# Second attention: maxima of two head pairs as four 64x64 matmuls, query operands filled by DMA

## The edit

A pair of maxima units is now formed together by four matmuls of 64 x 64, one for each head of two head pairs: the rows of a head (16 rows of ones or zeros and 48 of its parts) lie on one half of the partitions in `kst`, `qmx` and `qst`. A matmul of one column over all 128 rows stands in front of the four. Both banks must be free ahead of it. The distribution of units over the turns is another. The DMA of the queries writes each head's rows straight into `qmx`, whose other parts are zeroed once; two DMAs copy `qmx` to `qst` in place of the copy on VectorE, and the multiplication on GpSimd is gone. The key operands are loaded with six DMAs in place of three for each third. The rows that take off the maxima are 12 for each head of a pair in place of 24, with two multiplications in place of one.

```diff
@@ constants @@
-SR, MR = 6 * 2 * HD, 3 * NPAIR
+MR, QROWS = 3 * NPAIR // 2, 16
+K_ROWS = ((QROWS, 3), (QROWS + 24, 2), (QROWS + 40, 1))
@@ FirstKeys: the key operands, by head @@
-        self.kst = [sp.sb(f"kst{u}", [SR + MR, NPAIR, S], BF16) for u in range(2)]
+        self.kst = [sp.sb(f"kst{u}", [P, NPAIR, S], BF16) for u in range(2)]
...
+    def rows_of(self, dma, b, i, heads=(0, 1)):
+
+        for r in heads:
+            for row, n in K_ROWS:
+                at = 64 * r + row
+                dma(self.kst[b][at:at + HD * n, :, KT * i:KT * i + KT],
+                    self.kd[b, i][:, r, 0:n].rearrange("p c d k -> (c d) p k")).then_inc(self.s_kl[i], 16)
@@ attention: the order of units @@
-    MAXIMA = (1, 1, 1, 4, 4, 3, 4, 3, 3, 0, 0, 0)
+    MAXIMA = (2, 0, 2, 4, 4, 2, 4, 4, 2, 0, 0, 0)
     BANKS = 3
-    PLACE = 3
...
-                    units[j].insert(PLACE, ("values", j - VALUES))
+                    others = sum(kind != "max" for kind, _ in units[j])
+                    units[j].insert(others + 2, ("values", j - VALUES))
...
+        def freed_by_scalar(b, local):
+
+            last, now = ([kind for row in ring(c) for kind, _ in row] for c in (b - 1, b))
+            return (last + now)[len(last) + local] == "values"
@@ attention, sync @@
             def load_queries(b, u):
 
                 if has(b, 0, B):
-                    sync.wait_ge(s_qm, b + 1)
+                    sync.wait_ge(s_qs, 32 * (b + 1))
+                    sync.wait_ge(s_mp, b + 1)
                 for r in range(2):
-                    src = qd.rearrange("p c r d t -> (c r d) p t")[:, :, bass.ds((b + 2) * TP, T)]
-                    sync.dma_start(qraw[u][:, :, r, :], src).then_inc(s_ql[u], 16)
+                    dst = qmx[u][64 * r + QROWS:64 * r + 64, 0:QW].rearrange("q (p r t) -> q p r t", p=NPAIR, r=2)
+                    src = qd[:, r].rearrange("p c d t -> (c d) p t")[:, :, bass.ds((b + 2) * TP, T)]
+                    sync.dma_start(dst[:, :, r, :], src).then_inc(s_ql[u], 16)
+
+            def copy_queries(b, k, u, w):
+
+                if has(b, 1, B):
+                    sync.wait_ge(s_S, NCH * b)
+                sync.wait_ge(s_ql[w], 32 * (k + (1 + u)))
+                for r in range(2):
+                    rows = slice(64 * r + QROWS, 64 * r + 64)
+                    sync.dma_start(qst[w][rows, :], qmx[w][rows, 0:QW]).then_inc(s_qs, 16)
...
-                    for n, row in ((3, 0), (2, 48), (1, 80)):
-                        src = kd[u, i][:, 0:n].rearrange("p c r d k -> (c r d) p k")
-                        sync.dma_start(kst[u][row:row + 16 * n, :, KT * i:KT * i + KT], src).then_inc(s_kl[i], 16)
+                    early.rows_of(sync.dma_start, u, i)
@@ attention, tensor @@
-                    elif kind == "max":
-                        i, p = idx // NPAIR, idx % NPAIR
-                        if p == 0:
-                            pe.wait_ge(s_kl[i], 48 * (b + 2))
-                        if idx == 0:
-                            pe.wait_ge(s_qm, b + 2)
-                        last = nc.tensor.matmul(R[:, 0:KT], qmx[w][:, PW * p:PW * p + P],
-                                                kst[w][0:SR, p, KT * i:KT * i + KT], start=True, stop=True)
...
+                def form_maxima(even, odd):
+
+                    if freed_by_scalar(b, even.local - BANKS) or freed_by_scalar(b, odd.local - BANKS):
+                        even.free(pe)
+                    odd.free(pe)
+                    i, p = even.idx // NPAIR, even.idx % NPAIR
+                    if p == 0:
+                        pe.wait_ge(s_kl[i], 96 * (b + 2))
+                    if even.idx == 0:
+                        pe.wait_ge(s_ql[w], 32 * (k + (1 + u)))
+                        if isinstance(b, int) and b == -1:
+                            pe.wait_ge(s_ones, 64)
+                    nc.tensor.matmul(even.ps[:, 0:1], identb[:], identb[:, 0:1], start=True, stop=True)
+                    for n, unit in enumerate((even, odd)):
+                        for r in range(2):
+                            rows, at, cols = slice(64 * r, 64 * r + 64), 64 * (r ^ n), PW * (p + n) + T * r
+                            last = nc.tensor.matmul(unit.ps[at:at + 64, 0:KT], qmx[w][rows, cols:cols + 64],
+                                                    kst[w][rows, p + n, KT * i:KT * i + KT], start=True, stop=True)
+                        last.then_inc(s_full, 1)
@@ attention, vector @@
-                            v.reduce_max(mx[:, i, p:p + 1], R[0:PW, 0:KT], axis=AX_X).then_inc(freed, 1)
+                            at = NPAIR // 2 * (p % 2) + p // 2
+                            v.reduce_max(mx[:, i, at:at + 1], R[:, 0:KT], axis=AX_X).then_inc(freed, 1)
...
-                            rows = R[SR:SR + MR, 0:PW].unsqueeze(1).broadcast_to([MR, NPAIR, PW])
-                            v.tensor_tensor(qst[w][SR:SR + MR, :].rearrange("q (p t) -> q p t", p=NPAIR), rows,
-                                            own_pair[SR:SR + MR, :].rearrange("q (p t) -> q p t", p=NPAIR),
-                                            ALU.mult).then_inc(freed, 1)
+                            if has(b, 1, B):
+                                dve.wait_ge(s_S, NCH * b)
+                            for r in range(2):
+                                at = slice(64 * r, 64 * r + MR)
+                                placed, mine = (tile[at, :].rearrange("q (p r t) -> q p r t", r=2, t=PW)[:, :, r, :]
+                                                for tile in (qst[w], own_pair))
+                                rows = R[at, 0:PW].unsqueeze(1).broadcast_to([MR, NPAIR // 2, PW])
+                                last = v.tensor_tensor(placed, rows, mine, ALU.mult)
+                            last.then_inc(freed, 1)
...
-                    if j == 6 and has(b, -1, B - 2):
-                        if has(b, 1, B):
-                            dve.wait_ge(s_S, NCH * b)
-                        dve.wait_ge(s_qm, b + 2)
-                        v.tensor_copy(qst[w][0:SR, :], qmx[w][:, 0:QW]).then_inc(s_qs, 1)
@@ attention, gpsimd @@
+            for u in range(2):
+                fill.then(nc.gpsimd.memset(qmx[u][:], 0.0))
+                fill.then(nc.gpsimd.memset(qst[u][:], 0.0))
...
-                nc.gpsimd.tensor_tensor(qmx[u][:, 0:QW], qraw[u][:].rearrange("q p r t -> q (p r t)"), qmask[:], ALU.mult
-                                        ).then_inc(s_qm, 1)
```

More of the change, by code:

```diff
@@ L572, in gpsimd @@
             pool.wait_ge(self.s_kp[i], 6)
-        self.nc.gpsimd.memset(self.kst[0][SR:SR + MR, 0, :], 1.0).then_inc(self.s_one, 1)
+        for row in (0, 64):
+            self.nc.gpsimd.memset(self.kst[0][row:row + QROWS, 0, :], 1.0).then_inc(self.s_one, 1)
     def store(self, sync):
@@ L588, in stack @@
         if b and n % 2 == 0:
[L589 to L592, removed]
+            sync.wait_ge(self.s_kl[i], 96)
+        self.rows_of(sync.dma_start, b, i, (n % 2,))
     def fill_ones(self, sync):
-        sync.wait_ge(self.s_one, 1)
+        sync.wait_ge(self.s_one, 2)
         for u in range(2):
-            rest = self.kst[u][SR:SR + MR, 1 - u:NPAIR, :]
-            sync.dma_start(rest, self.kst[0][SR:SR + MR, 0:1, :].broadcast_to([MR, NPAIR - 1 + u, S])
-                           ).then_inc(self.s_ones, 16)
+            for row in (0, 64):
+                rest = self.kst[u][row:row + QROWS, 1 - u:NPAIR, :]
+                sync.dma_start(rest, self.kst[0][row:row + QROWS, 0:1, :].broadcast_to([QROWS, NPAIR - 1 + u, S])
+                               ).then_inc(self.s_ones, 16)
 def assign(nc, phase, tokens, rowmask, psL, experts_n, consts, bias, scale, take, put, weight, table, dest, d,
@@ L1102, in attention @@
         q32, qrest = sp.sb("q32", [P, NT * P]), sp.sb("qrest", [P, NT * P - 512])
-        qparts, mask32 = sp.sb("qparts", [P, 3, NT * P], BF16), sp.sb("mask32", [SR, QW])
-        s_mask, s_w, s_q, s_q32, s_B, s_qp, s_dve, s_bqs, s_fill, s_warm = (
-            sp.sem(n) for n in ("mask", "w", "q", "q32", "B", "qp", "dve", "bqs", "fill", "warm"))
+        qparts = sp.sb("qparts", [P, 3, NT * P], BF16)
+        s_q, s_q32, s_B, s_qp, s_dve, s_bqs, s_fill, s_warm = (
+            sp.sem(n) for n in ("q", "q32", "B", "qp", "dve", "bqs", "fill", "warm"))
         s_ones = early.s_ones
@@ L1111, in attention @@
         krest = sp.sb("krest", [P, NTH, KT])
[L1112 to L1116, removed]
+        qmx = [sp.sb(f"qmx{u}", [P, QW + 64 - T], BF16) for u in range(2)]
+        qst = [sp.sb(f"qst{u}", [P, QW], BF16) for u in range(2)]
+        mx, nmx, mrest = (sp.sb("mx", [P, NTH, NPAIR]), sp.sb("nmx", [P, 2, NPAIR // 2]),
+                          sp.sb("mrest", [P, 2, NPAIR // 2]))
+        mparts = sp.sb("mparts", [P, 2, 3, NPAIR // 2], BF16)
         sums = sp.sb("sums", [P, 2, 2, T])
@@ L1126, in attention @@
         s_free = [sp.sem(f"free{r}") for r in range(BANKS)]
-        s_full, s_qm, s_qs, s_mp, s_S, s_exp, s_PV, s_ou, s_rc, s_dm, s_set = (
```

(47 more changed lines are left out.)

31 lines of the change are left out of this document (14 added, 17 removed).

## What the kernel has to compute

```python
q = _split_heads(query_modal @ Wq.T + bq)
k = _split_heads(key_value_modal @ Wk.T + bk)
v = _split_heads(key_value_modal @ Wv.T + bv)
scale = HEAD_DIM ** (-0.5)
scores = jnp.einsum('bhnd,bhmd->bhnm', q, k) * scale
attn = jax.nn.softmax(scores, axis=-1)
x = jnp.einsum('bhnm,bhmd->bhnd', attn, v)
x = x.transpose(0, 2, 1, 3).reshape(query_modal.shape)
return x @ Wo.T + bo
```

## The kernel as it stood

| what | value |
|---|---|
| time, median of 3 runs | 1508.79 us (1508.2 to 1518.36) |
| profiled execution: its own time, span | 1514.83 us, 1513.1 us |
| PE busy | 1221.7 us (81%) |
| PEld (weight loads) busy | 778.8 us (51%) |
| DVE busy | 979.3 us (65%) |
| ACT busy | 630.2 us (42%) |
| POOL busy | 435.4 us (29%) |
| mean granted clock of PE | 0.92 |

### One profiled run, no edit

The page is one execution under the profiler, slowest core; times in us unless marked ns, Lnnn a source line. Parts: engine busy times, 40 slices in busy tenths (PEclk is TensorE's granted clock), DMA queues, the critical chain, the costliest instruction groups (busy, mean ns, idle before and its releaser), DMA issues. The chain is left out here.

```text
span 1513.1 us, 37808 instructions
## 1 busy us (share of the span) xinstructions
PE 1221.7 (81%) x13724; PEld 778.8 (51%) x13725; DVE 979.3 (65%) x2219; ACT 630.2 (42%) x1023; POOL 435.4 (29%) x376
## 2 busy tenths in 40 slices
PE   4788885596289789999999999999999999935883
PEld 3365553364145445555555555555555555633652
DVE  5365557321778657877878878778778788575333
ACT  2111114243225445555555555555555555631331
POOL 0000004575122224224233233242242332004662
PEclk9899996698569989999999999999999999957997
DMA  7588975597327977887787787788877877130113
GB/s 202 168 261 274 285 218 161 143 223 183 90 101 160 252 140 158 149 160 156 152 172 156 159 160 156 160 158 154 161 157 150 172 157 153 23 84 22 40 38 91
DMA packets 275677, 232.90 MB, mean 154 GB/s; under 512 B 64769, under 2 KB 260617, under 8 KB 275500
## 3 DMA queue, kind: packets, MB, share of 16 engines
q1 hardware_dynamic: 270332, 221.90, 64.8%
q0 software_dynamic: 4480, 8.01, 2.3%
q10 hardware_dynamic: 816, 2.36, 0.4%
HBM read 180.51 MB, written 51.81 MB: 154 GB/s over the span
## 5 line engine op out<-in xcount | busy, mean ns | idle before, releaser
L1489 DVE TENSOR_REDUCE at_mx<-at_psR 112x1 f32<-112x500 f32 x768 | 481.3, 671 | 45.1 <-PE at_psR L1312 22.8
L1412 ACT ACTIVATE at_prob<-at_psS 128x896 f32<-128x896 f32 (+1 forms) x384 | 352.1, 917 | 177.5 <-PE at_psS L1352 173.5
L1312 PE MATMUL at_psR<-all_kst,at_qmx 96*128 96x500 bf16 x768 | 264.8, 388 | 26.8 <-POOL at_qmx L1562 10.7
L1352 PE MATMUL at_psS<-at_qst,all_kst 120*128 120x112 bf16 (+1 forms) x3072 | 218.0, 214 | 8.5 <-DVE at_qst L1504 7.9
L1370 PE MATMUL at_psO<-at_prob,at_val 128*17 128x112 f32 x6144 | 222.9, 263 | 0.6 <-ACT at_prob L1412 0.5
L1352 PEld LDWEIGHTS at_psS<-at_qst,all_kst 120*128 120x128 bf16 (+1 forms) x3072 | 180.9, 100 | 59.0 <-issue 31.2
L1551 POOL TENSOR_TENSOR at_kparts<-at_krest,at_zeros 128x500 bf16<-128x500 f32 x90 | 112.1, 1246 | 335.2 <-DVE at_krest L1482 335.2
L1370 PEld LDWEIGHTS at_psO<-at_prob,at_val 128*17 128x17 f32 x6144 | 125.0, 97 | 125.5 <-issue 104.5
L1428 ACT COPY at_val<-at_psR 128x256 f32<-128x256 f32 (+2 forms) x224 | 73.3, 342 | 231.5 <-PE at_psR L1320 231.5
L1320 PE MATMUL at_psR<-all_c_wvT,at_ctxT 128*128 128x128 f32 (+1 forms) x768 | 124.4, 285 | 19.4 <-DVE at_mx L1489 18.6
L1320 PEld LDWEIGHTS at_psR<-all_c_wvT,at_ctxT 128*128 128x128 f32 (+1 forms) x768 | 101.6, 191 | 68.9 <-DVE at_mx L1489 65.4
(11 more groups left out here) (264 smaller groups left out, 1480.3 us busy)
## 6 DMA issues: line engine op xcount, KB each, us to landing
all_kst<-k_parts SPq DMA_DIRECT2D x96, 375.0 KB, 6.8
k_parts<-at_kparts SPq DMA_DIRECT2D x270, 125.0 KB
vi_side<-in_ctx SPq DMA_DIRECT2D x32, 768.0 KB, 7.3
vi_ctxT<-in_ctxT SPq DMA_DIRECT2D x16, 1500.0 KB, 10.2
all_kst<-k_parts SPq DMA_DIRECT2D x96, 250.0 KB, 7.5
at_ctxT<-in_ctxT SPq DMA_DIRECT2D x32, 750.0 KB, 5.2
all_kst<-k_parts SPq DMA_DIRECT2D x96, 125.0 KB, 8.2
ff_w<-in_L_w SPq DMA_DIRECT2D x32, 256.0 KB, 6.7
```

The source lines that it names most:

```text
L1312: last = nc.tensor.matmul(R[:, 0:KT], qmx[w][:, PW * p:PW * p + P], kst[w][0:SR, p, KT * i:KT * i + KT], start=True, stop=True)
L1352: last = nc.tensor.matmul(psS[0:n, j % 2, p // 4, PW * (p % 4):PW * (p % 4) + PW], kst[u][:, p, P * j:P * j + n], qst[u][:, PW * p:PW * p ...
L1412: nc.scalar.activation(prob[j % 2][0:n, :].rearrange("p (a q) -> p a q", a=2), psS[0:n, j % 2, :, 0:QW // 2], ACT.Exp).then_inc(s_exp, 1)
L1489: v.reduce_max(mx[:, i, p:p + 1], R[0:PW, 0:KT], axis=AX_X).then_inc(freed, 1)
```

## Expected

VectorE was taken to set the pace: waits of 3.3 and 0.2 us a round, less 1.2 (copy), 0.8 (idle time absorbed) and 0.3 (keys), gave +1.2 us a round, about +38 us: 1547 us, range 1503 to 1574.

## Timing with the edit

The kernel now needs 7.1% more time.

The changed kernel takes 1616.39 us (median, 1613.37 to 1625.77) against 1509.03 us before (four executions of each): a ratio of 1.071, 95% interval 1.067 to 1.075, or 107 us. The profiled executions have spans of 1616.5 and 1513.1 us.

| stretch | before, us | after, us | difference |
|---|---|---|---|
| up to the table load of ScalarE that opens the second attention | 399.75 | 416.86 | +17.1 |
| from there to the first maximum | 17.5 | 14.7 | -2.8 |
| first to last maximum (32 rounds) | 889.5 | 977.5 | +88.0 |
| from the last maximum to the end | 206.3 | 207.4 | +1.1 |

A forecast was written before the change was run, and what follows sets the result against it.

The forecast's parts named there:

- the first mechanism: Second attention's maxima: a pair needs two of three banks at once, so VectorE runs out of work, five places a round.
- The wait itself: VectorE ahead of pairs of maxima: five waits of 0.65 us a round, 3.3 us, and a partial sixth of 0.2 us.
- The offsets: Savings per round set against the wait: 1.2 us for VectorE's query copy, 0.3 us for shorter TensorE work among the keys.
- shorter work among the keys: TensorE's work among the keys in each round of the second attention gets shorter, saving 0.3 us a round.
- DMA has slack: Operand loads: DMA carries them with more, smaller issues but has slack; no cost was entered in the sum.
- The rival on record: Second attention: TensorE's freed time readies pairs early, VectorE hardly waits, the copy's 1.17 us comes off; about 1473 us; faster: 0.17.

## Review

### Why the prediction was wrong

The forecast was a kernel slower by 38 us (1547 us, at most 1574); measured were 1616 us. The direction and the first mechanism were right, the size was not.

**Main cause.** A pair of maxima waits until two of three PSUM banks are free, and VectorE, which frees them, then has nothing to read until the pair is formed. With that wait and the new order in the kernel before, and nothing else, it takes 1578.5 us; with the order alone 1517.3 us: the wait costs 61 us of the 107. In the changed kernel the idle time of VectorE ahead of the maxima grew by 77 us, where the rounds grew by 88 us. The other way round agrees: the changed kernel with one full-array matmul for each maximum, each behind its own bank and in the old order, takes 1552.1 us, 64 us less. That edit also takes away the quarters and their one-column matmuls, so the 64 us aren't the wait's alone.

**The wait itself: right.** The prediction read a round trip of 0.65 us from the chain behind the maxima and counted five a round and a small one, 3.5 us in all, of which 0.8 us were idle time that was there already. The gaps measured 0.60 to 0.61 us, 199 waits or 6 a round. VectorE's idle time ahead of the maxima that a pair ended is 114.0 us, 3.6 us a round, and all its idle time ahead of them rose from 45.1 to 122.2 us, 2.4 us a round. With the old matmuls and the same wait the gaps are 0.48 to 0.55 us and come to 97.6 us.

**The offsets: the step that failed by most.** The sum took 1.2 us a round off for the copy on VectorE and 0.3 us for shorter work among the keys, 48 us in all. Neither showed. The kernel before with only the new order and the wait has steady rounds of 29.6 to 29.8 us; the changed kernel, without the copy and with less work for TensorE, has steady rounds of 30.3 us, not shorter ones. Of the 0.6 us between them, 0.5 us is the longer round trip: VectorE idles 114.0 us for a pair in place of 97.6 us, and the one-column matmul starts 0.11 us ahead of the quarters.

The copy had been read from one round (1173 ns). Over all rounds its mean was 901 ns, and with the new order and the wait 385 ns; in the round that was read it ran beside GpSimd's multiplication. The two multiplications behind the maxima take 2 x 0.62 us where the one took 1.10 us. And VectorE, which the prediction took to set the pace, was the less busy engine: 472 of 600 us in the kernel before, against 556 us for TensorE. TensorE's own work on the maxima fell by 1.2 us a round, where the prediction estimated 2 us.

Among the keys, the first three turns of a round went from 8.0 to 9.8 us, as the keys and the values wait for the readers of units three places ahead. The new order does that alone (9.7 us), but where each unit waits for its own bank the other nine turns fall from 19.8 to 18.1 us and make it good; with the wait for both banks they stay at 20.1 us, and at 20.6 us in the changed kernel.

Without these two offsets the prediction's sum would be 2.7 us a round or about 86 us, and the rounds grew by 88 us. That is an agreement of numbers; that no part of the 88 us is the loads' is not shown.

**"DMA has slack": the second step that failed.** The prediction passed over the loads in one sentence and gave them nothing in the sum. Each third of the key operands is now six DMAs of 24, 24, 16, 16, 8 and 8 rows in place of three of 48, 32 and 16. Splitting them so in the kernel before, alone, made it 1645 us, 132 us slower, part of it at a lower clock of TensorE (0.93 in the window from 630 to 1230 us). With the new order and the wait for both banks, and the old matmuls and query path, it made 1644 us, 65 us more than without the split.

The changed kernel doesn't pay that in its rounds. They are steady, the clock in that window is 1.00, and TensorE waited 0.7 us in it for the context, against 2.3 us before and 55.3 us with the split alone. It takes 1616 us where the kernel with order, wait and split takes 1644 us; what in the rest of the change makes the loads cheaper is open. Where it does pay is ahead of the attention, 17 us that the prediction didn't have: there the loads stand between the expert weights, and TensorE waited 5.7 to 10.4 us for weights in three kernels with three loads a third, and 21.9 to 32.4 us in the five with those six pieces. Not all of the 17 us is theirs, as the start of the attention differs by up to 8 us without any change of the loads. Nothing in the diff says "experts"; the first loads of the keys are issued there. And it would pay more with faster rounds: of the 40 us that stay with full-array matmuls behind their own banks, 12 us lie ahead of the attention, and most others in rounds of up to 35.5 us, in some of which TensorE waits for the context. That those are the loads' doing is argued from the split alone in the kernel before.

**The rival on record** (the freed time of TensorE makes pairs ready early, 1473 us) didn't occur: TensorE gave up 39 us of busy time on the maxima, but it can't start before VectorE has freed the second bank, whatever time it has. The Trainium skill, page "TensorEngine Tiling (Array Packing)", section "Performance Considerations", says that tiling speeds up TensorE but not the emptying of PSUM, which may become the bottleneck. The trace agrees: a maximum takes VectorE 0.67 us before and after. Quarters that are formed for one unit at a time, each behind its own one-column matmul, need more of TensorE, not less: in a round of 30.5 us it was busy for 30.1 us.

### What to carry to other kernels

Joining two units of a ring into one wait takes a buffer out of the ring. With three banks and a busy reader, count for each unit who read the bank that it waits for; where both of a pair were read by the busy engine, the whole round trip lands on it. A change of layout that turns a few wide DMAs into more narrow ones is a change of its own: price it wherever those DMAs are issued, also in phases that the change doesn't name, and try it alone. A mean busy share of the DMA engines well below 1 is no proof of slack. And work taken off an engine counts in a sum only where the round waits for that engine: compare two kernels that differ in it before it is set against a cost.

### What the runs showed of the hardware that was not expected

- VectorE's copy of 96x896 bf16 took 0.39 us alone and 1.17 us beside GpSimd's multiplication (806.66 to 807.83 us, the multiplication from 805.71 to 807.59 us): it ended 0.24 us behind the end of the multiplication, where a copy that began only then would have ended 0.39 us behind it. The Trainium skill, page "SBUF — State Buffer", section "Who interferes with whom", says that a copy of VectorE in a mode with two ports and GpSimd exclude each other for a whole instruction; the trace agrees within 0.15 us.
- Rows that stay the same in bytes but come in six DMAs in place of three made the kernel 3.5% slower with equal pieces of 16 rows and 8.8% slower with pieces of 24, 16 and 8 rows, while five pieces cost 0.9% and four 0.5%.
- The kernel with 24 one-column matmuls a round in place of 12 had 147 loads of instructions in place of 30, and stalls of TensorE of up to 10.5 us.
- With the loads of the keys split in the kernel before, TensorE stood idle for 1.5 us, and a group of eight matmuls behind that took 0.93 us in place of 0.56 us; over the next 10 us, with another 5.8 us idle, the granted clock was 0.50. The kernel before and the changed one had 1.00 in the same 600 us.
- Four 64x64 matmuls of 500 columns over two banks took 0.41 us from the first start to the last end, where two matmuls of 96 rows by 128 columns took 0.59 to 0.60 us.
